# The four scans of a state as two pairs with two weighings between them

## The edit

The second two of the four scans of a state move two pairs later, so that two weighings stand between the pairs of scans. GpSimd's product with C becomes two instructions on halves of the channels, each waiting for its own two scans; `hc_done` now counts two for each state, and its waits count accordingly.

```diff
@@ sync
                         if i >= 2:
-                            sp.wait_ge(s[done], GROUPS[i - 2][-1] + 1)
+                            sp.wait_ge(s[done], (GROUPS[i - 2][-1] + 1) * (1 if j == 0 else 2))
@@ gpsimd
                 def times_C(n):
 
                     g = GROUP_OF[n]
-                    pool.wait_ge(s["scan_done"], DB * (n + 1))
                     pool.wait_ge(c_ld[g % 2], 16 * (g // 2 + 1))
                     pool.wait_ge(s["y_done"], n + 1)
-                    pool.tensor_tensor(hC[:], h[:, n % HB], spread(Cb, n), ALU.mult).then_inc(s["hc_done"], 1)
+                    for ds in (slice(0, DB // 2), slice(DB // 2, DB)):
+                        pool.wait_ge(s["scan_done"], DB * n + ds.stop)
+                        pool.tensor_tensor(hC[:, ds], h[:, n % HB, ds], spread(Cb, n)[:, ds], ALU.mult).then_inc(
+                            s["hc_done"], 1)
 
                 def after(n):
 
                     times_C(n)
-                    pool.wait_ge(s["hc_done"], n + 1)
+                    pool.wait_ge(s["hc_done"], 2 * (n + 1))
                     pool.tensor_tensor(y[:], y[:], hC[:], ALU.add).then_inc(s["y_done"], 1)
@@ vector
                         if n >= HB:
-                            dve.wait_ge(s["hc_done"], n - HB + 1)
+                            dve.wait_ge(s["hc_done"], 2 * (n - HB + 1))
...
                 for n in range(NS):
                     for d in range(DB):
-                        at = OWN_AT + PAIRS * n
+                        at = OWN_AT + PAIRS * n + 2 * (2 * d // DB)
                         scans.setdefault(at if at < ALL - 2 else ALL, []).append((n, d))
...
-                dve.wait_ge(s["hc_done"], OWN_LAST[0] + 1)
+                dve.wait_ge(s["hc_done"], 2 * (OWN_LAST[0] + 1))
```

## What the kernel has to compute

```python
dA = jnp.exp(jnp.einsum('bld,dn->lbdn', delta, A))
dBu = jnp.einsum('bld,bln,bld->lbdn', delta, Bp, u)

def step(h, inp):
    dA_t, dBu_t = inp
    h = dA_t * h + dBu_t
    return (h, h)
_, hs = jax.lax.scan(step, h0, (dA, dBu))
y = jnp.einsum('lbdn,bln->bld', hs, Cp)
y = y + D_skip * u
```

## Baseline

| | |
|---|---|
| time, median of 3 runs | 505.4 us (503.58 to 518.29) |
| profiled execution | 503.23 us, span of its slowest core 501.2 us |
| PE, share busy | 398.2 us, 79% |
| DVE (VectorE) | 378.2 us, 75% |
| ACT (ScalarE) | 311.9 us, 62% |
| POOL (GpSimd) | 120.6 us, 24% |
| weighings, L856 | 112, 130.4 us busy, mean 1214 ns |
| scans, L871 | 64, 48.3 us busy, mean 817 ns |
| product with C, L766 | 15, 35.9 us busy, mean 2394 ns |
| `dBu`, L757 | 16, 38.2 us busy, mean 2391 ns |
| addition to `y`, L772 | 14, 33.8 us busy, mean 2412 ns |
| DVE busy, 200 to 280 us | 73.7 of 80 us; PE 73.9 us |

### Its profile

The page is one execution under the profiler, slowest core; times in us unless marked ns, Lnnn a source line. Parts: engine busy times, 40 slices in busy tenths (PEclk is TensorE's granted clock), DMA queues, the critical chain, the costliest instruction groups (busy, mean ns, idle before and its releaser), DMA issues. The chain is left out here.

```text
span 501.2 us, 6937 instructions; the slowest of 8 cores (491.3 to 501.2 us)
## 1 busy us (share of the span) xinstructions
PE 398.2 (79%) x2632; PEld 232.5 (46%) x2632; DVE 378.2 (75%) x456; ACT 311.9 (62%) x467; POOL 120.6 (24%) x61
## 2 busy tenths in 40 slices
PE   3999966358699898989898988055496989998765
PEld 2554322138566565656565664042252434443453
DVE  0989299987488999999999999964188987763423
ACT  1667988547997786969696963012112666686432
POOL 0010000000240666666665555624000000000000
PEclk9999989657799999999999999667787999998958
DMA  7570002064510010201201010047893930000000
GB/s 199 128 180 13 0 0 63 0 91 44 149 43 0 2 43 1 42 8 36 35 11 42 1 22 2 0 130 152 123 135 62 202 95 2 2 2 1 0 1 21
DMA packets 21826, 26.13 MB, mean 52 GB/s; under 512 B 7958, under 2 KB 17255, under 8 KB 21384
## 3 DMA queue, kind: packets, MB, share of 16 engines
q1 hardware_dynamic: 20304, 24.73, 24.2%
q10 hardware_dynamic: 1488, 0.93, 0.7%
HBM read 22.33 MB, written 3.30 MB: 51 GB/s over the span
## 5 line engine op out<-in xcount | busy, mean ns | idle before, releaser
L856 DVE TENSOR_TENSOR weighted<-tiled_ps,duT 128x1024 f32<-128x1024 f32 x112 | 130.4, 1214 | 19.6 <-PE tiled_ps L802 19.6
L802 PEld LDWEIGHTS tiled_ps<-ident,decay 128*128 128x128 f32 x896 | 98.9, 143 | 59.1 <-ACT decay L739 32.7
L802 PE MATMUL tiled_ps<-ident,decay 128*128 128x128 f32 x896 | 114.9, 279 | 10.1 <-DMA place<-in_place 5.0
L739 ACT ACTIVATE decay<-S,A 128x896 f32<-128x896 f32 x124 | 118.1, 1032 | 0.0
L1374 DVE TENSOR_REDUCE half<-max_ps 128x1 f32<-128x802 f32 x64 | 61.2, 988 | 22.8 <-PE max_ps L1217 21.9
L1361 ACT ACTIVATE PT<-exp_ps 128x512 f32<-128x512 f32 (+1 forms) x104 | 57.6, 594 | 32.0 <-PE exp_ps L1241 31.4
L821 PE MATMUL sum_ps<-weighted,Bm 128*2 128x512 f32 x448 | 58.3, 592 | 8.3 <-DVE weighted L856 8.3
L766 POOL TENSOR_TENSOR hC<-h,C_spread 128x1024 f32<-128x1024 f32 x15 | 35.9, 2394 | 78.8 <-DVE h L871 78.8
L871 DVE TENSOR_TENSOR_SCAN h<-dA,h,dBu 128x256 f32<-128x256 f32 x64 | 48.3, 817 | 1.5 <-DVE h L862 1.4
L1217 PE MATMUL max_ps<-Kg,Qg 99*128 99x401 bf16 x128 | 36.1, 372 | 10.6 <-issue 6.1
L757 POOL TENSOR_TENSOR dBu<-du_own,B_spread 128x1024 f32<-128x1024 f32 x16 | 38.2, 2391 | 0.0
(11 more groups left out here) (159 smaller groups left out, 481.2 us busy)
## 6 DMA issues: line engine op xcount, KB each, us to landing
Kg<-scratch_kd SPq DMA_DIRECT2D x24, 200.1 KB
scratch_kd<-kpart SPq DMA_DIRECT2D x6, 384.0 KB, 6.9
B_spread<-scratch_bcd SPq DMA_DIRECT2D x8, 256.0 KB, 4.7
C_spread<-scratch_bcd SPq DMA_DIRECT2D x8, 256.0 KB, 4.3
xT<-in_xT_before SPq DMA_DIRECT2D x4, 451.0 KB, 8.5
mask_in<-in_mask SPq DMA_DIRECT2D x1, 1601.0 KB, 12.0
ctx<-in_ctxT SPq DMA_DIRECT2D x3, 512.0 KB, 8.1
w_in<-in_WinT SPq DMA_DIRECT2D x2, 512.0 KB, 10.0
```

The costliest lines, as they stand in the source:

```text
L739: act.activation(E[:, q % EB, d, :], S[:, d, p * SW:(p + 1) * SW], ACT.Exp, scale=A[:, d, n:n + 1]).then_inc(s["exp_done"], 1)
L802: mm = pe.transpose(tiled[p % TB][:, j, d * P:(d + 1) * P], E[:, (SPANS * n + b * SPANS // NB) % EB, d, at:at + P], keep["ident"][:])
L856: dve.tensor_tensor(W[:, p % WB], tiled[p % TB][:], duT[:, 2 * i:2 * i + 2, :], ALU.mult).then_inc(s["mult_done"], 1)
```

## Measured

The kernel now needs 0.97% less time.

The kernel after takes 499.02 us, median of 7 runs, against 503.9 us for the kernel before, also of 7 runs: a ratio of 0.9903, with a 95% interval of 0.9874 to 0.9932, or 4.9 us less. The profiled execution took 501.5 us; the span of its slowest core is 499.5 us.

The account below looks back on a forecast made before the run. VectorE was taken to set the state loop's pace, TensorE close behind, with GpSimd limiting the gain. A loop gain of 5.4 us less about 0.5 us at the end, net 5 us, gave 500.4 us, range 495.5 to 505.5 us.

Parts of the forecast that it names:

- the split saves three waits of 0.50 us in two states: State loop: without three VectorE waits for transposes, two states take 21.6 us instead of 23.11 us, 10.8 us per state.
- GpSimd's chain: State loop: GpSimd's work is done 6.2 us after the second scan pair, which ends 5.0 us in, together 11.2 us.
- The scans would run into `dBu` by 0.4 us in every state: State loop: a 10.8 us loop meets GpSimd's product, so about 11.1 us per state, saving 5.4 us over twelve intervals.
- State 13's product beside its own scans: End of the stage: state 13's product starts beside its own last two scans, costing about 0.5 us.
- The net 5 us: Whole kernel: everything later waits for the loop, so the net gain comes off the end, giving about 500.4 us.
- The way to the slower side: State loop: a scan pair meets a product in every state, losing 1.5 us per state, about 523 us; over 2% slower: 0.06.

## Looking back

### Why the total was right, though two of its terms were not

The main cause of the gain is the order of the scans. With four scans together (2.68 us) no weighing frees a PSUM tile, TensorE stalls for up to 1.3 us, and VectorE runs dry afterwards; with two weighings between two pairs, VectorE's waits for transposes fell from 7.5 us in 15 waits to 2.5 us in 5, over 115 us. GpSimd taken out of the way in both kernels (its addition to `y` halved), the twelve states took 132.05 us with the scans split and 138.66 us with them together: the change is worth 6.6 us where nothing clashes, and as GpSimd's end doesn't set the pace of the kernel before (the same halved addition there moved its twelve states by 0.01 us), that is the scans' order. These two kernels differ in the halves of the product too, but the kernel with the scans split and the product whole gives the same figure: its two states took 24.03 us, of which 2.02 us were scans held beside `dBu`, and the remaining 22.01 us are 1.10 us under the 23.11 us before, or 6.6 us in twelve states. Of this the kernel after keeps 3.96 us, since a scan still meets GpSimd's next product (`dBu`, the input of a later state's scans) in every second state, and it gains another 0.84 us behind the loop. The measured gain is 4.9 us.

- **VectorE sets the pace with TensorE close behind; the split saves three waits of 0.50 us in two states.** The mechanism was right, the size slightly off: two of the three waits went. VectorE's third wait, 0.49 us in two states, still stands in the timeline of the kernel after, as does the 0.20 us before the scans.
- **GpSimd's chain ends 6.2 us after the second pair, and that pair 5.0 us after the first begins.** Both held: 211.38 to 217.58 us is 6.20 us, and 206.44 to 211.38 us is 4.94 us.
- **The scans would run into `dBu` by 0.4 us in every state, leaving 11.1 us for a state and a gain of 5.4 us.** This term was over-sized. It measured 11.23 us for a state and 3.96 us. The forecast took all intervals between two first pairs as equal, but they alternate: 10.51 us and 11.95 us. In the long one GpSimd is done in time; in the short one the overlap is 0.63 us and the pair takes 0.44 us longer. With one wait left over as well, two states lost 1.10 us of waits and other time (from 23.11 us to the 22.01 us that they take where nothing clashes) and got 0.44 us back as a clash, which leaves the 22.45 us of the kernel after (134.71 us over six).
- **State 13's product beside its own scans costs 0.5 us at the end.** This had the wrong sign, for the end as a whole: those four scans did take 0.96 us longer (3.63 us, not 2.67 us), but the stretch before them lost a wait (11.62 us, not 12.22 us), VectorE no longer waited 0.33 us for `h0`, and the last eight scans took 0.75 us less. The end became 0.84 us shorter.
- **The sum.** The net 5 us came out as 4.8 us in the trace because the two misses, 1.4 us too much in the loop and 1.3 us too little at the end, nearly cancel; that is luck. The forecast also had the whole net gain come off the end, as everything later waits for the loop. Between the two profiled executions only 1.7 us did, as the part behind the stage took 2.3 us longer in the one of the kernel after and the loop began 0.8 us later; that part varies by over 4 us between the cores of one execution, and it is the medians of seven runs, 4.9 us apart, that agree with the step. The likeliest time, 500.4 us, was 1.4 us above the 499.02 us measured; it was reckoned from a median of 505.4 us, and the fuller set of runs of the kernel before has 503.9 us.
- **The way to the slower side: GpSimd falls behind and every state's scans meet a product.** This is real, and what keeps the change from it is the halved product. With the scans split and the product left whole, the kernel took 509.6 us, 1.1% more than before: each first pair was held, by 0.51 and 1.51 us in turn. These 2.02 us on top of the 22.01 us of an undisturbed loop are the 24.03 us that two states took there. The forecast's 523 us for this case put the loss too high.
- **Neither half of the change helps alone.** The product in halves with the scans left together took 523.3 us: the first half ran beside the third and fourth scans in every state and made the block 3.63 us long. That is 11.7 us of the 18.2 us by which the twelve states grew; the other 6.5 us came with a granted clock of about half in four stretches.

The Trainium skill's page "SBUF — State Buffer", section "Who interferes with whom", says that a VectorE instruction with two SBUF inputs contends with a GpSimd instruction that reads SBUF, and its section "Summary: rules for kernel authors" that the second one to issue is blocked until the first finishes. The traces agree, but for about 0.2 us. A scan reads `dA` and `dBu`, both in SBUF; with the scans split and the product whole, the one that began at 218.59 us beside a `dBu` that ran until 220.30 us lasted 2,251 ns, and the scan behind it 720 ns: 1.5 of the 1.71 us of overlap were lost. The first of these sections also says that a VectorE instruction with at most one SBUF input, outside the 2-port modes, doesn't contend. The weighings have their other operand in PSUM, and the trace agrees: two of them took 2.32 us with a half product beside them in the kernel after (from 207.76 us), and 2.32 us with GpSimd idle where the scans were split and the product whole (from 209.41 us).

### What to carry to other kernels

When two engines feed each other through a few buffers and one of them has other work to fit in, put that work in smaller pieces between the shared steps (here 1.4 us twice and not 2.7 us once); it can pay even though no work is saved. Before moving the pieces, lay the intervals between them side by side rather than their mean, and check on which of them a third engine's work will fall: here the split scans alone lost 1.1%, the halved product alone lost 3.9%, and both together gained 1.0%.

### What the runs showed of the hardware

- The loss of a scan beside a GpSimd product is nearly the overlap itself: 0.44 us for 0.63 us, and 1.51 us for 1.71 us, so about 0.2 us less than the overlap in both.
- It works the other way too, in part: with the product in halves and the scans together, a half product that started beside a scan with about 0.4 us still to run took 1.53 us and not 1.28 us, and the scan behind took 1.69 us and not 0.73 us.
- In that same kernel a wait of TensorE of 2.24 us in an otherwise busy loop was followed in four of six cases on the slowest core (three to five on the others) by a granted clock of 0.53, and 16 transposes took 3.53 us and not 1.97 us. In the kernel before and after, with waits of at most 1.3 us in the loop, the clock stood at 1.00 from 160 to 300 us.
